# Token mixing: the high and coarse table rows of a group copied to PSUM, and read from there by VectorE's products

## The chip, the cores and the metric

The kernel runs on one core of a Trainium2 chip. The metric is the device time of one execution in microseconds (us), from the first instruction to the last; three runs of the kernel before gave 1238.49, 1238.64 and 1239.0 us, a median of 1238.64 us.

## The reference

The program is a one-layer vision tower: token mixing, then attention, then a routed feed-forward network. The change touches token mixing alone. There, for each of 256 channels h and 64 complex modes n, a kernel over 512 steps is summed, for each of 32 inputs C:

```python
dt = exp(log_dt)
w = -exp(log_w_real) + 1j * w_imag
dtA = w * dt[:, None]                              # h, n
Cm = Cc * (exp(dtA) - 1.0) / w                     # c, h, n
K = einsum('chn,hnl->chl', Cm, exp(dtA[:, :, None] * arange(512)))
h = 2 * K.real                                     # 32, 256, 512
h = h + attention(layernorm(h))
h = h + experts(layernorm(h))
```

## The kernel before

**Tables.** `build_tables` computes powers of `exp(dtA)` once. A step l of 512 is written as l = 128 m + 16 a1 + a0, with m in 0 to 3, a1 in 0 to 7, a0 in 0 to 15. So there are three kinds of table, each 128 partitions (64 modes, real and imaginary part) by rows by 256 channels in SBUF: low rows for a0 (`lo_cos`, `lo_sin`, 16 rows), high rows for a1 (`hi_a`, `hi_b`, 8 rows; `Cm`'s common factor is in them) and coarse rows for m = 1 to 3 (`coarse_a`, `coarse_b`, 3 rows). A row holds the 256 channels next to each other, so two rows of one channel lie 1,024 bytes apart.

**Token mixing.** `mix_tokens` goes over 32 groups g of 8 channels. A group makes, for each channel, a left factor of 128 by 128 (modes by the 128 fine steps) and a right factor of 128 by 128 (modes by 4 coarse steps times 32 inputs), and TensorE multiplies them. The left factor is a sum of two products, q = high a times low cosine and q_part = high b times low sine; TensorE adds the two by accumulating in PSUM. The group's 8 channels are two halves s = 0, 1 of 4, and a half is one bank: 4 channels times two terms are 8 matmuls in fp32, which the trace shows as pairs (16 records). Each half has one `q` and one `q_part` buffer, so TensorE has to be through with half s of a group before the same half of the next group is made.

**Who does what in a group.** Each engine runs its own list in order; semaphores tie them together.

- VectorE: `p_end` (L431: adds the two parts of the right factor), `q_start(0)` and `q_start(1)` (L422: q of both halves), `q_part(1)` (L426: q_part of half 1), and `p_start(g + 1)` (L414: the next group's first part of the right factor, coarse a times input). `p_end` waits for GpSimd's part and for `p_start`; `q_start(s)` waits until TensorE is through with half s of the group before.
- GpSimd: `q_part(g)` (L364: q_part of half 0, after TensorE is through with half 0 of the group before) and `p_part(g + 1)` (L357: coarse b times the exchanged input, after `p_end(g)`).
- ScalarE: `store` (L394: both banks into `h_t`, once TensorE has filled them) and `copy_c` (L388: the inputs as the m = 0 block of the right factor of the group after next).
- TensorE: half 0, then half 1 (L463).
- SyncE's queue: four loads of the inputs `c` (L72), two groups ahead, in two buffers.

The q products read the low rows with a step of 1,024 bytes from one element to the next; the high value beside it is repeated 16 times. The products of the right factor read runs of 32 inputs, and repeat the coarse value over each run. All operands of VectorE and GpSimd here lie in SBUF. The 8 banks of PSUM were one list of tensors for the whole kernel; token mixing used the first four.

After token mixing comes `tower`, which the change doesn't touch except that its 8 banks are allocated after those of token mixing are given back.

Of the kernel before, what the change touches and what calls it, by code (L numbers as in the profile page):

```python
# [14 lines left out]
F32 = mybir.dt.float32  # L15
# [4 lines left out]
ALU = mybir.AluOpType  # L20
# [3 lines left out]
P = 128  # L24
# [51 lines left out]
def build_tables(nc, D, T, sem, c_here):  # L76

    H = D["log_dt"].shape[0]
    N = D["w_imag"].shape[0]
    M = T["coarse_a"].shape[1] + 1  # L80
# [25 lines left out]
    with nc.Block() as block:  # L106
# [14 lines left out]
        @block.gpsimd  # L121
        def _(pool):
            G = nc.gpsimd
            chain = Chain(pool, pool_chain)
            chain.step(G.memset(T["ident"][:], 0.0))
            chain.step(G.affine_select(out=T["ident"][:], in_=T["ident"][:], compare_op=ALU.not_equal, fill=1.0,
                                       base=0, pattern=[[-1, P]], channel_multiplier=1))
            chain.step(G.iota(T["ids_int"][:], pattern=[[1, T["expert_ids"].shape[1]]], base=0, channel_multiplier=0))
            G.tensor_copy(T["ident_b"][:], T["ident"][:]).then_inc(consts_set, 1)
            G.tensor_copy(T["ident16"][:], T["ident"][:]).then_inc(consts_set, 1)  # L130

            pool.wait_ge(inputs_here, 5 * DMA)
# [16 lines left out]
            G.tensor_tensor(T["coarse_a"][:], T["cosine"][:, co, :], T["size"][:, co, :], ALU.mult)  # L149
            G.tensor_tensor(T["coarse_b"][:], T["frac"][:, co, :], T["size"][:, co, :], ALU.mult)  # L150

            def low_cosines(some):
                G.tensor_tensor(T["lo_cos"][:, some, :], T["cosine"][:, some, :], T["size"][:, some, :], ALU.mult)

            pool.wait_ge(waves_ready, 2)
            low_cosines(slice(0, LO_HALF))

            pool.wait_ge(hi_scaled, 1)
            pool.wait_ge(v_known, 1)
            for to, v in (("sin_vi", "vi"), ("sin_vr", "vr")):  # L160
                G.tensor_tensor(T[to], T["frac"][:, hi, :], T[v][:].unsqueeze(1).to_broadcast([P, CO0 - HI0, H]), ALU.mult)\
                    .then_inc(sin_v_ready, 1)
            low_cosines(slice(LO_HALF, FINE_LO))

        @block.vector
        def _(dve):
# [93 lines left out]
            dve.wait_ge(hi_scaled, 1)  # L260
            co = T["cosine"][:, HI0:CO0, :]
            for to, v in (("hi_a", vr), ("hi_b", vi)):
                step(V.tensor_tensor(T[to][:], co, v[:].unsqueeze(1).to_broadcast([P, CO0 - HI0, H]), ALU.mult))
            dve.wait_ge(sin_v_ready, 1)
            V.tensor_tensor(T["hi_a"][:], T["hi_a"][:], T["sin_vi"], ALU.subtract)
            dve.wait_ge(sin_v_ready, 2)
            V.scalar_tensor_tensor(out=T["hi_b"][:], in0=T["hi_b"][:], scalar=-1.0, in1=T["sin_vr"],
                                   op0=ALU.mult, op1=ALU.subtract)

        @block.scalar  # L270
# [25 lines left out]
def mix_tokens(nc, D, T, W, PS, sem, c_here):  # L296
# [2 lines left out]

    H = D["log_dt"].shape[0]  # L300
    N = D["w_imag"].shape[0]
    M = T["coarse_a"].shape[1] + 1
    B = D["c"].shape[3]
    GROUPS = H // GROUP
    HALF = GROUP // 2
    A1 = FINE // FINE_LO

    c_copied = sem("c_copied")
    q_part_ready = sem("q_part_ready")
    p_part_ready = sem("p_part_ready")  # L310
    p_first = sem("p_first")
# [7 lines left out]

        return (g - p) * 2 * DMA + 4 * DMA  # L320

    def fine(table, q):
        return T[table][:, :, bass.ds(q * HALF, HALF)].rearrange("p a h -> p h a")

    def low(table, q):
        return fine(table, q).unsqueeze(2).to_broadcast([P, HALF, A1, FINE_LO])

    def high(table, q):
        return fine(table, q).unsqueeze(3).to_broadcast([P, HALF, A1, FINE_LO])

    def coarse(table, g):
        return T[table][:, :, bass.ds(g * GROUP, GROUP)].unsqueeze(3).to_broadcast([P, M - 1, GROUP, B])

    def over_steps(c):
        return c.unsqueeze(1).to_broadcast([P, M - 1, GROUP, B])

    with nc.Block() as block:

# [11 lines left out]
        def _(pool):  # L350
            G = nc.gpsimd

            def p_part(g, p, first):
                pool.wait_ge(c_here[p], c_count(g, p))
                if not first:
                    pool.wait_ge(p_ready, g)
                G.tensor_tensor(W["p_part"][:], coarse("coarse_b", g), over_steps(T["c"][p][:, 1, :, :]), ALU.mult)\  # L357
                    .then_inc(p_part_ready, 1)

            def q_part(g, first):  # L360

                if not first:
                    pool.wait_ge(products_ready, 2 * g - 1)
                G.tensor_tensor(W["q_part"][0][:], high("hi_b", 2 * g), low("lo_sin", 2 * g), ALU.mult)\  # L364
                    .then_inc(q_part_ready, 1)

            p_part(0, 0, True)
# [40 lines left out]
        def _(dve):  # L408
            V = nc.vector

            def p_start(g, p):

                dve.wait_ge(c_here[p], c_count(g, p))
                V.tensor_tensor(W["p"][p][:, 1:M, :, :], coarse("coarse_a", g), over_steps(T["c"][p][:, 0, :, :]), ALU.mult)\  # L414
                    .then_inc(p_first, 1)

            def group(g, p, first, last):
                def q_start(s):
                    q = 2 * g + s
                    if not first or p:  # L420
                        dve.wait_ge(products_ready, q - 1)
                    V.tensor_tensor(W["q"][s][:], high("hi_a", q), low("lo_cos", q), ALU.mult).then_inc(q_ready, 1)  # L422

                def q_part(s):
                    q = 2 * g + s
                    V.tensor_tensor(W["q_part"][s][:], high("hi_b", q), low("lo_sin", q), ALU.mult).then_inc(q_part_too, 1)  # L426

                def p_end():
                    dve.wait_ge(p_part_ready, g + 1)
                    dve.wait_ge(p_first, g + 1)  # L430
                    V.tensor_tensor(W["p"][p][:, 1:M, :, :], W["p"][p][:, 1:M, :, :], W["p_part"][:], ALU.add)\  # L431
                        .then_inc(p_ready, 1)

                p_end()
                q_start(0)
# [4 lines left out]

            p_start(0, 0)
            group(0, 0, True, False)
            group(1, 1, True, False)
# [610 lines left out]
def build(nc, D, out):  # L1054
# [7 lines left out]
    with ExitStack() as ctx:  # L1062
# [12 lines left out]
        PS = [ctx.enter_context(nc.psum_tensor(f"bank{i}", [P, 512], F32)) for i in range(8)]  # L1075

        with ExitStack() as token_stack:
            HI = FINE // FINE_LO
            T.update(tiles(token_stack, {
                "lo_cos": ([P, FINE_LO, H], F32), "lo_sin": ([P, FINE_LO, H], F32),  # L1080
                "hi_a": ([P, HI, H], F32), "hi_b": ([P, HI, H], F32),
                "coarse_a": ([P, M - 1, H], F32), "coarse_b": ([P, M - 1, H], F32), "quarter": ([P, 1], F32),
                "signed_turn": ([P, 1], F32),
            }))
            T["c"] = [token_stack.enter_context(nc.sbuf_tensor(f"c_{p}", [P, 2, GROUP, B], F32)) for p in range(2)]
            c_here = [sem(f"c_here{p}") for p in range(2)]

# [18 lines left out]
            with ExitStack() as work_stack:  # L1106
# [4 lines left out]
                mix_tokens(nc, D, T, W, PS, sem, c_here)  # L1111
# [48 lines left out]
```

## Time and profile before

| what | value |
|---|---|
| median of three runs | 1238.64 us (1238.49 to 1239.0) |
| profiled execution, its span | 1238.1 us |
| tables, up to the start of token mixing | about 90 us |
| token mixing, 32 groups | from 90.2 to about 326 us |
| tower | from about 326 us to the end |
| busy over the span: TensorE, VectorE, ScalarE, GpSimd | 83%, 84%, 58%, 38% |
| VectorE busy from 90 to 330 us | 230.74 of 240 us |

The shares over the whole span are averages of three stages with different limits; only those from 90 to 330 us speak of the stage that is changed. The profiled execution's span lies 0.5 us below the median. A row of a timeline gives the start, the duration, the engine, the line, the operation, the operands (what is written, then what is read) with shapes, and the number of instructions that are merged in it.

### The profile page before, as it was taken

The page shows a single profiled execution, that of the slowest core. Times are in us where ns is not written, and L with a number is a line of the kernel's source. Part 1 is how long each engine was busy: PE and PEld are TensorE (multiplying, and loading weights), DVE is VectorE, ACT ScalarE, POOL GpSimd, SP SyncE. Part 2 cuts the span into 40 slices and gives each one's busy share as a digit, 9 for nine tenths or more (in the row PEclk, how much of TensorE's full clock was granted, in tenths as well). Part 3 has the DMA queues.
Part 4 walks back from the last instruction along what each step waited for, and adds up shares of the span by engine and source line. Part 5 has one row for each costly group of instructions (what it writes and reads, how often), then busy time and mean ns, then how long its engine had stood idle before and what let it go on. Part 6 is the DMA issues. An engine that isn't in the chain of part 4 may idle for free.

```text
span 1238.1 us, 22742 instructions
## 1 busy us (share of the span) xinstructions
PE 1024.9 (83%) x6818; PEld 622.6 (50%) x6912; DVE 1042.0 (84%) x2359; ACT 716.0 (58%) x1159; POOL 466.8 (38%) x618
## 2 busy tenths in 40 slices
PE   0006665666579999999999999999999999999997
PEld 0006565655435555555555555555555555555553
DVE  8999999999557888788888888888888788888885
ACT  6302333323456776677767666776776677667753
POOL 1675556455542323333223333322233333222321
PEclk9998989889889999999999999999999999999999
DMA  1001111111370000110100001001000110100001
GB/s 30 0 0 35 40 37 34 34 40 37 43 94 27 35 34 34 54 39 34 42 34 34 34 34 59 34 34 42 34 34 34 40 53 34 42 34 34 34 17 43
DMA packets 34417, 45.19 MB, mean 37 GB/s; under 512 B 12640, under 2 KB 22240, under 8 KB 34400
## 3 DMA queue, kind: packets, MB, share of 16 engines
q1 hardware_dynamic: 24912, 41.84, 9.5%
q0 software_dynamic: 9488, 3.15, 2.3%
q8 instruction: 8, 0.13, 0.0%
q14 instruction: 9, 0.07, 0.0%
HBM read 15.09 MB, written 16.78 MB: 26 GB/s over the span
## 4 chain that ended last, share of the span: by engine, by line
PE 50%; ACT 7%; issue 7%; DVE 6%; POOL 3%; POOLq 0%; ACTq 0%; DVEq 0%
PE bank L64 11%; PE bank L729 9%; PE bank L675 5%; PE bank L750 5%; PE bank L677 4%; PE bank L676 4%; PE bank L641 4%; PE bank L643 3%; PE bank L642 3%; ACT yt L816 3%; ACT x_hi L839 2%; DVE stats L910 2%; ACT p_hi L821 2%; POOL scale L598 2%; PE bank L713 1%
## 5 line engine op out<-in xcount | busy, mean ns | idle before, releaser
L463 PE MATMUL bank<-p,q 128*128 128x128 f32 x512 | 116.9, 314 | 175.6 <-DVE q L422 144.4
L729 PE MATMUL bank<-up,yt 128*128 128x512 bf16 x961 | 232.9, 379 | 3.4
L596 POOL TENSOR_SCALAR scale<-moments 128x1 f32<-128x1 f32 x128 | 28.3, 221 | 522.4 <-DVE moments L913 519.5
L463 PEld LDWEIGHTS bank<-p,q 128*128 128x128 f32 x512 | 87.9, 215 | 187.8 <-issue 109.3
L394 ACT ACTIVATE h_t<-bank 128x512 f32 (+1 forms) x64 | 66.7, 1042 | 162.4 <-PE bank L463 162.4
L729 PEld LDWEIGHTS bank<-up,yt 128*128 128x128 f16 x1024 | 98.8, 98 | 99.9 <-DVE hidden L970 0.6
L970 DVE SCALAR_TENSOR_TENSOR hidden<-bank,gates,silu 128x128 bf16<-128x128 f32 x512 | 140.7, 343 | 1.6 <-ACT silu L826 1.5
L821 ACT ACTIVATE p_hi<-bank 128x512 f16<-128x512 f32 x128 | 76.1, 594 | 83.5 <-PE bank L64 79.4
L750 PE MATMUL bank<-down,hidden_t 128*128 128x512 bf16 x481 | 116.0, 382 | 3.4 <-DVE hidden_t L978 1.7
L463 PE MATMUL bank<-p,q_part 128*128 128x128 f32 x512 | 110.0, 300 | 0.0
L826 ACT ACTIVATE silu<-bank 128x512 f32<-128x512 f32 x128 | 76.3, 596 | 55.8 <-PE bank L729 55.4
L422 DVE TENSOR_TENSOR q<-hi_a,lo_cos 128x512 f32 (+1 forms) x64 | 104.5, 1669 | 0.4
L930 DVE TENSOR_TENSOR p_lo<-bank,p_hi 128x512 f16<-128x512 f32 x128 | 88.3, 690 | 18.1 <-ACT p_hi L821 17.0
L641 PE MATMUL bank<-x_hi 128*128 128x512 f16 x256 | 98.4, 384 | 2.2 <-ACT probs L811 1.2
L675 PE MATMUL bank<-p_hi,xt_hi 128*128 128x512 f16 x256 | 98.0, 383 | 2.6 <-ACT x_hi L839 0.5
L811 ACT ACTIVATE probs<-bank,neg_max 128x512 f32<-128x512 f32 x128 | 86.7, 679 | 19.9 <-DVE neg_max L917 19.9
L642 PE MATMUL bank<-x_lo,x_hi 128*128 128x512 f16 x256 | 97.8, 382 | 0.0
L643 PE MATMUL bank<-x_hi,x_lo 128*128 128x512 f16 x256 | 97.8, 382 | 0.0
L917 DVE TENSOR_REDUCE neg_max<-bank 128x1 f32<-128x512 f32 x128 | 87.8, 686 | 11.8 <-PE bank L643 10.4
L677 PE MATMUL bank<-p_hi,xt_lo 128*128 128x512 f16 x256 | 97.5, 381 | 0.0
L676 PE MATMUL bank<-p_lo,xt_hi 128*128 128x512 f16 x256 | 97.5, 381 | 0.0
L983 DVE TENSOR_TENSOR h_t<-bank,h_t 128x512 f32 (+1 forms) x64 | 43.9, 686 | 58.5 <-PE bank L677 58.5
(152 smaller groups left out, 2313.9 us busy)
## 6 DMA issues: line engine op xcount, KB each, us to landing
out<-h_t SPq DMA_DIRECT2D x64, 256.0 KB, 2.0
h<-h_t SPq DMA_DIRECT2D x31, 512.0 KB, 2.9
c<-in_c SPq DMA_DIRECT2D x128, 64.0 KB, 2.2
up<-in_w POOLq DMA_DIRECT2D x16, 128.0 KB, 4.3
down<-in_w POOLq DMA_DIRECT2D x1, 1024.0 KB, 10.6
h_t<-in_log_dt SPq DMA_DIRECT2D x1, 128.0 KB, 2.9
h_t<-in_w_imag SPq DMA_DIRECT2D x2, 64.0 KB, 2.5
h_t<-in_log_w_real SPq DMA_DIRECT2D x2, 64.0 KB, 2.4
```

Source lines behind the costliest of these rows:

```text
L64: return nc.tensor.matmul(out, in_, ident, is_transpose=True, start=start, stop=stop, skip_group_check=True)
L422: V.tensor_tensor(W["q"][s][:], high("hi_a", q), low("lo_cos", q), ALU.mult).then_inc(q_ready, 1)
L463: last = nc.tensor.matmul(PS[2 * p + s][:, h * P:(h + 1) * P], W[term][s][:, h, :, :].rearrange("p a1 a0 -> p (a1 a0)"), W["p"][p][:, :, s ...
L641: mm(bank, hi[:, rows], hi, start=(c == 0), stop=False)
L642: mm(bank, hi[:, rows], lo, start=False, stop=False)
L643: last = mm(bank, lo[:, rows], hi, start=False, stop=(c == HC - 1))
L675: mm(A[c][:], hi, W["p_hi"][:, j, :], start=(j == 0), stop=False)
L676: mm(A[c][:], hi, W["p_lo"][:, j, :], start=False, stop=False)
L677: last = mm(A[c][:], lo, W["p_hi"][:, j, :], start=False, stop=(j == LC - 1))
L729: last = mm(F[2 * half + w][:], W["yt"][:, c, 0, k, :], W["up"][:, k, half, w, :], start=(k == 0), stop=(k == LC - 1))
L750: last = mm(O_BANK[:], W["hidden_t"][:, c, e, :], W["down"][:, e, :], start=(e == 0), stop=(e == E - 1))
L970: last = V.scalar_tensor_tensor(out=W["hidden"][:, c, half * HALF + e, :], in0=F[2 * half + 1][:, e * P:(e + 1) * P], scalar=W["gates"][:, ...
```

## The change

- `hi_a`, `hi_b` and `coarse_a` become three views of one SBUF tile `high` of 19 rows (8 + 8 + 3). `coarse_b` stays as it was. The table stage writes the same values with the same instructions.
- PSUM during token mixing: four banks `mix0` to `mix3` for the products, two banks `stage0` and `stage1`, and a two-bank tensor `turned`.
- ScalarE gets one instruction per group, `put_stage(g)`: it copies the 19 rows of the group's 8 channels (152 elements per partition) into `stage[g % 2]`, after VectorE's last read of that buffer (`q_part_too`, two groups back). In ScalarE's list it stands ahead of `store`.
- `q_start` and `q_part` of VectorE read the high value from `stage` instead of from SBUF; `p_start` reads the coarse value from `stage` and writes `turned` in PSUM instead of `p` in SBUF; `p_end` reads `turned` and `p_part` and writes `p`. Every VectorE product so has one operand in PSUM and one in SBUF.
- GpSimd's two products read SBUF as before (`kept_high`, `kept_coarse`).
- Waits: `p_start` also waits for `staged` and for `p_ready` of the group before; `p_end` waits until TensorE is through with the group two back, whose `p` buffer it now is the first to overwrite.

```diff
+    def stage(p):
+        return W["stage"][p][:, 0:ROWS * GROUP].rearrange("p (a h) -> p a h", a=ROWS)
+    def staged_high(p, first, s):
+        return stage(p)[:, first:first + A1, s * HALF:(s + 1) * HALF].rearrange("p a h -> p h a")\
+            .unsqueeze(3).to_broadcast([P, HALF, A1, FINE_LO])
+    def staged_coarse(p):
+        return stage(p)[:, 2 * A1:ROWS, :].unsqueeze(3).to_broadcast([P, M - 1, GROUP, B])
+    turned = W["turned"][:, 0:(M - 1) * GROUP * B].rearrange("p (m h b) -> p m h b", m=M - 1, h=GROUP)
...
+            def put_stage(g, p, first):
+                if not first:
+                    act.wait_ge(q_part_too, g - 1)
+                S.activation(stage(p), T["high"][:, :, bass.ds(g * GROUP, GROUP)], ACT.Copy).then_inc(staged, 1)
...
+            put_stage(0, 0, True)
+            put_stage(1, 1, True)
             copy_c(0, 0, True)
             copy_c(1, 1, True)
             with act.Fori(0, GROUPS // 2 - 1) as i:
                 for p in range(2):
+                    put_stage(2 * i + p + 2, p, False)
                     store(2 * i + p, p)
                     copy_c(2 * i + p + 2, p, False)
...
             def p_start(g, p):
                 dve.wait_ge(c_here[p], c_count(g, p))
-                V.tensor_tensor(W["p"][p][:, 1:M, :, :], coarse("coarse_a", g), over_steps(T["c"][p][:, 0, :, :]), ALU.mult)\
+                dve.wait_ge(staged, g + 1)
+                if not (isinstance(g, int) and g == 0):
+                    dve.wait_ge(p_ready, g)
+                V.tensor_tensor(turned, staged_coarse(p), over_steps(T["c"][p][:, 0, :, :]), ALU.mult)\
                     .then_inc(p_first, 1)
...
-                    if not first or p:
+                    if not first:
                         dve.wait_ge(products_ready, q - 1)
-                    V.tensor_tensor(W["q"][s][:], high("hi_a", q), low("lo_cos", q), ALU.mult).then_inc(q_ready, 1)
+                    V.tensor_tensor(W["q"][s][:], staged_high(p, 0, s), low("lo_cos", q), ALU.mult).then_inc(q_ready, 1)
...
-                    V.tensor_tensor(W["q_part"][s][:], high("hi_b", q), low("lo_sin", q), ALU.mult).then_inc(q_part_too, 1)
+                    V.tensor_tensor(W["q_part"][s][:], staged_high(p, A1, s), low("lo_sin", q), ALU.mult)\
+                        .then_inc(q_part_too, 1)
...
-                    V.tensor_tensor(W["p"][p][:, 1:M, :, :], W["p"][p][:, 1:M, :, :], W["p_part"][:], ALU.add)\
-                        .then_inc(p_ready, 1)
+                    if not first:
+                        dve.wait_ge(products_ready, 2 * g - 2)
+                    V.tensor_tensor(W["p"][p][:, 1:M, :, :], turned, W["p_part"][:], ALU.add).then_inc(p_ready, 1)
```

## Rows read from the trace of the kernel before

**Rows 1.** Windows, one stretch: PE, PEld, DVE, ACT, POOL busy; granted clock; DMA.

```profile
90.00:330.00 240.00, 150.82 (x1032) 138.25 (x1032) 230.74 (x164) 74.37 (x97) 131.71 (x68) 0.91 0.12 33
```

**Rows 2.** Groups of instructions by line: busy us, mean ns | idle before.

```profile
L422 DVE TENSOR_TENSOR q<-hi_a,lo_cos 128x512 f32 (+1 forms) x64 | 104.5, 1669 | 0.4
...
L414 DVE TENSOR_TENSOR p<-coarse_a,c 128x768 f32<-128x768 f32 x32 | 60.2, 1882 | 0.3 <-PEq L106 0.3
L431 DVE TENSOR_TENSOR p<-p,p_part 128x768 f32<-128x768 f32 x32 | 38.7, 1210 | 3.3
```

**Rows 3.** VectorE's timeline over one group in the loop, and the next group's start.

```profile
202.66 0.96 DVE L431 TENSOR_TENSOR p<-p,p_part 128x768 f32<-128x768 f32 x1
203.54 3.32 DVE L422 TENSOR_TENSOR q<-hi_a,lo_cos 128x512 f32 x2
...
207.73 2.14 DVE L414 TENSOR_TENSOR p<-coarse_a,c 128x768 f32<-128x768 f32 x1
209.97 0.96 DVE L431 TENSOR_TENSOR p<-p,p_part 128x768 f32<-128x768 f32 x1
```

**Rows 4.** GpSimd's timeline over the same group.

```profile
203.87 2.06 POOL L357 TENSOR_TENSOR p_part<-coarse_b,c 128x768 f32<-128x768 f32 x1 [2.13 <-DVE p L431]
206.96 2.10 POOL L364 TENSOR_TENSOR q_part<-hi_b,lo_sin 128x512 f32 x1 [1.02 <-PE bank L463]
```

**Rows 5.** GpSimd's two products: shortest, median and longest, ns.

```profile
L357 POOL TENSOR_TENSOR p_part<-coarse_b,c x32: 1478/2122/2167, 90.2 to 313.0; 128x768 f32<-128x768 f32 x32
...
L364 POOL TENSOR_TENSOR q_part<-hi_b,lo_sin x32: 1362/2084/2977, 91.7 to 316.1; 128x512 f32 x28, 128x512 f32<-128x512 f32 x4
```

**Rows 6.** VectorE's timeline where GpSimd had nothing running: late in the loop, last group.

```profile
301.55 1.06 DVE L426 TENSOR_TENSOR q_part<-hi_b,lo_sin 128x512 f32 x1
302.52 0.96 DVE L414 TENSOR_TENSOR p<-coarse_a,c 128x768 f32<-128x768 f32 x1
303.58 1.95 DVE L431 TENSOR_TENSOR p<-p,p_part 128x768 f32<-128x768 f32 x1
...
319.19 0.96 DVE L431 TENSOR_TENSOR p<-p,p_part 128x768 f32<-128x768 f32 x1
320.07 2.01 DVE L422 TENSOR_TENSOR q<-hi_a,lo_cos 128x512 f32<-128x512 f32 x2
321.99 1.07 DVE L426 TENSOR_TENSOR q_part<-hi_b,lo_sin 128x512 f32<-128x512 f32 x1
```

**Rows 7.** The tower: GpSimd's and VectorE's timelines at one moment.

```profile
602.33 1.15 POOL L609 TENSOR_TENSOR x_lo<-whole,x_hi 128x512 f16<-128x512 f32 x1
...
602.84 0.68 DVE L983 TENSOR_TENSOR h_t<-bank,h_t 128x512 f32 x1
```

**Rows 8.** Two lines of the tower, VectorE and GpSimd: shortest, median, longest, ns.

```profile
L983 DVE TENSOR_TENSOR h_t<-bank,h_t x64: 676/691/693, 358.5 to 1208.5; 128x512 f32 x56, 128x512 f32<-128x512 f32 x8
...
L619 POOL TENSOR_TENSOR y_lo<-whole,y_hi x64: 1150/1156/1163, 364.5 to 1213.6; 128x512 f16<-128x512 f32 x64
```

**Rows 9.** VectorE's timeline in the table stage: a product of 256 elements, all in SBUF.

```profile
55.96 0.42 DVE L236 TENSOR_TENSOR h_t<-h_t 128x256 f32<-128x256 f32 x1
```

**Rows 10.** TensorE's timeline: first product of all and the second's start; one product later.

```profile
95.77 0.77 PE L463 MATMUL bank<-p,q 128*128 128x128 f32 x2 [95.77 <-DVE q L422]
...
99.31 0.63 PE L463 MATMUL bank<-p,q 128*128 128x128 f32 x2
...
200.74 0.48 PE L463 MATMUL bank<-p,q 128*128 128x128 f32 x2 [1.28 <-ACT h_t L394]
...
202.40 0.39 PE L463 MATMUL bank<-p,q_part 128*128 128x128 f32 x2
204.72 0.48 PE L463 MATMUL bank<-p,q 128*128 128x128 f32 x2 [1.93 <-DVE q L422]
```

**Rows 11.** ScalarE's copies in token mixing, shortest, median, longest, ns.

```profile
L394 ACT ACTIVATE h_t<-bank x64: 1024/1039/1080, 99.7 to 325.4; 128x512 f32 x60, 128x512 f32<-128x512 f32 x4
...
L388 ACT ACTIVATE p<-c x32: 400/418/433, 90.2 to 313.0; 128x256 f32<-128x256 f32 x32
```

**Rows 12.** SyncE's loads of one group, in the timeline of all engines.

```profile
303.66 2.41 SPq L72 DMA_DIRECT2D c<-in_c  x4
```

More of the change, by code:

```diff
@@ L79, in build_tables @@
     N = D["w_imag"].shape[0]
-    M = T["coarse_a"].shape[1] + 1
+    M = T["coarse_b"].shape[1] + 1
     POWERS = [a0 for a0 in range(FINE_LO)] + [FINE_LO * a1 for a1 in range(FINE // FINE_LO)] \
@@ L148, in _ @@
             co = slice(CO0, ALL)
-            G.tensor_tensor(T["coarse_a"][:], T["cosine"][:, co, :], T["size"][:, co, :], ALU.mult)
+            G.tensor_tensor(T["coarse_a"], T["cosine"][:, co, :], T["size"][:, co, :], ALU.mult)
             G.tensor_tensor(T["coarse_b"][:], T["frac"][:, co, :], T["size"][:, co, :], ALU.mult)
@@ L262, in _ @@
             for to, v in (("hi_a", vr), ("hi_b", vi)):
-                step(V.tensor_tensor(T[to][:], co, v[:].unsqueeze(1).to_broadcast([P, CO0 - HI0, H]), ALU.mult))
+                step(V.tensor_tensor(T[to], co, v[:].unsqueeze(1).to_broadcast([P, CO0 - HI0, H]), ALU.mult))
             dve.wait_ge(sin_v_ready, 1)
-            V.tensor_tensor(T["hi_a"][:], T["hi_a"][:], T["sin_vi"], ALU.subtract)
+            V.tensor_tensor(T["hi_a"], T["hi_a"], T["sin_vi"], ALU.subtract)
             dve.wait_ge(sin_v_ready, 2)
-            V.scalar_tensor_tensor(out=T["hi_b"][:], in0=T["hi_b"][:], scalar=-1.0, in1=T["sin_vr"],
+            V.scalar_tensor_tensor(out=T["hi_b"], in0=T["hi_b"], scalar=-1.0, in1=T["sin_vr"],
                                    op0=ALU.mult, op1=ALU.subtract)
@@ L301, in mix_tokens @@
     N = D["w_imag"].shape[0]
-    M = T["coarse_a"].shape[1] + 1
+    M = T["coarse_b"].shape[1] + 1
     B = D["c"].shape[3]
@@ L306, in mix_tokens @@
     A1 = FINE // FINE_LO
+    ROWS = 2 * A1 + M - 1
     c_copied = sem("c_copied")
+    staged = sem("staged")
     q_part_ready = sem("q_part_ready")
@@ L320, in c_count, with kept_high, kept_coarse @@
         return (g - p) * 2 * DMA + 4 * DMA
-    def fine(table, q):
-        return T[table][:, :, bass.ds(q * HALF, HALF)].rearrange("p a h -> p h a")
     def low(table, q):
[L326 to L332, printed above, removed]
+        fine = T[table][:, :, bass.ds(q * HALF, HALF)].rearrange("p a h -> p h a")
+        return fine.unsqueeze(2).to_broadcast([P, HALF, A1, FINE_LO])
+    def kept_high(q):
+        return T["hi_b"][:, :, bass.ds(q * HALF, HALF)].rearrange("p a h -> p h a")\
+            .unsqueeze(3).to_broadcast([P, HALF, A1, FINE_LO])
[3 more added lines that the diff above has]
+        return stage(p)[:, first:first + A1, s * HALF:(s + 1) * HALF].rearrange("p a h -> p h a")\
+            .unsqueeze(3).to_broadcast([P, HALF, A1, FINE_LO])
+    def staged_coarse(p):
+        return stage(p)[:, 2 * A1:ROWS, :].unsqueeze(3).to_broadcast([P, M - 1, GROUP, B])
+    def kept_coarse(g):
+        return T["coarse_b"][:, :, bass.ds(g * GROUP, GROUP)].unsqueeze(3).to_broadcast([P, M - 1, GROUP, B])
     def over_steps(c):
         return c.unsqueeze(1).to_broadcast([P, M - 1, GROUP, B])
+    turned = W["turned"][:, 0:(M - 1) * GROUP * B].rearrange("p (m h b) -> p m h b", m=M - 1, h=GROUP)
     with nc.Block() as block:
@@ L356, in p_part @@
                     pool.wait_ge(p_ready, g)
-                G.tensor_tensor(W["p_part"][:], coarse("coarse_b", g), over_steps(T["c"][p][:, 1, :, :]), ALU.mult)\
+                G.tensor_tensor(W["p_part"][:], kept_coarse(g), over_steps(T["c"][p][:, 1, :, :]), ALU.mult)\
                     .then_inc(p_part_ready, 1)
@@ L363, in q_part @@
                     pool.wait_ge(products_ready, 2 * g - 1)
-                G.tensor_tensor(W["q_part"][0][:], high("hi_b", 2 * g), low("lo_sin", 2 * g), ALU.mult)\
+                G.tensor_tensor(W["q_part"][0][:], kept_high(2 * g), low("lo_sin", 2 * g), ALU.mult)\
                     .then_inc(q_part_ready, 1)
@@ L442, in _ @@
             group(0, 0, True, False)
-            group(1, 1, True, False)
+            group(1, 1, False, False)
             with dve.Fori(1, GROUPS // 2 - 1) as i:
@@ L1074, in build @@
         })
-        PS = [ctx.enter_context(nc.psum_tensor(f"bank{i}", [P, 512], F32)) for i in range(8)]
         with ExitStack() as token_stack:
@@ L1080, in build @@
                 "lo_cos": ([P, FINE_LO, H], F32), "lo_sin": ([P, FINE_LO, H], F32),
-                "hi_a": ([P, HI, H], F32), "hi_b": ([P, HI, H], F32),
-                "coarse_a": ([P, M - 1, H], F32), "coarse_b": ([P, M - 1, H], F32), "quarter": ([P, 1], F32),
+                "high": ([P, 2 * HI + M - 1, H], F32), "coarse_b": ([P, M - 1, H], F32), "quarter": ([P, 1], F32),
                 "signed_turn": ([P, 1], F32),
             }))
+            T["hi_a"] = T["high"][:, 0:HI, :]
+            T["hi_b"] = T["high"][:, HI:2 * HI, :]
+            T["coarse_a"] = T["high"][:, 2 * HI:2 * HI + M - 1, :]
             T["c"] = [token_stack.enter_context(nc.sbuf_tensor(f"c_{p}", [P, 2, GROUP, B], F32)) for p in range(2)]
@@ L1110, in build @@
                 W["p_part"] = work_stack.enter_context(nc.sbuf_tensor("p_part", [P, M - 1, GROUP, B], F32))
-                mix_tokens(nc, D, T, W, PS, sem, c_here)
+                with ExitStack() as mix_psum:
+                    PS = [mix_psum.enter_context(nc.psum_tensor(f"mix{i}", [P, 512], F32)) for i in range(4)]
+                    W["stage"] = [mix_psum.enter_context(nc.psum_tensor(f"stage{i}", [P, 512], F32)) for i in range(2)]
+                    W["turned"] = mix_psum.enter_context(nc.psum_tensor("turned", [P, 1024], F32))
+                    mix_tokens(nc, D, T, W, PS, sem, c_here)
+        PS = [ctx.enter_context(nc.psum_tensor(f"bank{i}", [P, 512], F32)) for i in range(8)]
         with ExitStack() as tower_stack:
```

## Prediction

> **What bounds the kernel now.** I began with the busy shares of the stage that is changed, not with those of the whole span. Over token mixing VectorE is busy 230.74 of 240 us, TensorE 150.82, GpSimd 131.71 and ScalarE 74.37 [rows 1]: VectorE sets the pace, and nothing there waits for long. So the question is what its busy time consists of. The groups by line say that the same instruction has very different durations: q 1,669 ns on average, the first part of the right factor 1,882 ns, the sum 1,210 ns, while VectorE's idle time before all of them adds up to about 4 us [rows 2]. In the timeline of one group the sum of the right factor starts at 202.66 and again at 209.97: a group takes 7.31 us. In it the two q together take 3.32 us and the first part 2.14 us [rows 3].
>
> GpSimd's timeline shows where the excess lies [rows 4]. Its q_part ends at 206.96 + 2.10 = 209.06; VectorE's first part, in flight since 207.73, ends at 209.87, 0.81 us behind it. GpSimd's p_part ends at 205.93, and VectorE's second q, whose duration alone is about 1.04 us, ends at 206.86, 0.93 us behind it. Where GpSimd has nothing running, the first part takes 0.96 us, the sum 0.96 us, and two q together 2.01 us [rows 6]. So of two instructions that read two SBUF operands each on these two engines, one waits until the other has ended, and its wait is booked as busy time. GpSimd pays as well: its products take 1.48 and 1.36 us at the shortest and over 2 us at the median [rows 5].
>
> **What the wait costs.** From the groups by line: q 104.5 us against 64 x 1.005 = 64.3, so 40.2; the first part 60.2 against 32 x 0.95 = 30.4, so 29.8; the sum 38.7 against 32 x 0.96 = 30.7, so 8.0 [rows 2, 6]. Together 78 us. From starts to starts where nothing is in the way: q_part to first part 0.97, first part to sum 1.06, sum to q 0.88, the two q 1.92 [rows 6]: together 4.82 us a group (0.88 is 320.07 less 319.19).
>
> **Is the wait gone with one operand in PSUM?** The tower has the case. At 602.33 GpSimd starts a product that reads two SBUF tensors and ends at 603.48; VectorE's sum of a PSUM bank and an SBUF row runs inside it, from 602.84, in 0.68 us, and the GpSimd one takes 1.15 us [rows 7]. Over the whole tower the two kinds never stray: 676 to 693 ns, and 1,150 to 1,163 ns [rows 8]. So such a pair doesn't hold each other up; I take the whole 78 us as removed, from VectorE and at GpSimd too.
>
> **What a PSUM operand costs.** VectorE with both operands in SBUF takes 0.42 us for 256 elements [rows 9] and 0.96 us for 768 [rows 6]; the line between them gives 0.69 us for 512, and the row with one operand in PSUM is 0.691 us [rows 8]. So a dense PSUM operand costs nothing more, and I take 0. The Trainium skill says otherwise ("VectorE: DVE Perf Modes", the TRN2 errata): 120 fixed cycles from PSUM against 58 from SBUF, at 0.96 GHz 65 ns more an instruction. By it the five instructions of 32 groups would cost an estimated 10 us more, and the sum below would end near 1,174 us; the rows above show no such difference.
>
> The q products need 1.04 us where a dense 512 takes 0.69. Their low operand steps from row to row of its table, and it stays in SBUF; the high value is repeated 16 times. I keep 1.04. The price of a stepped element is thus 0.35 us over 512, and the bounds are: the step ceases to matter when the operands come from different memories (0.69), or the PSUM operand adds as much again (1.39). No row has VectorE writing PSUM, as the first part now does; its bounds are 0 and the same 0.35 us, and I take 0, since a read of PSUM costs 0.
>
> **ScalarE's copy.** 152 elements a group. A copy of 256 takes 0.42 us [rows 11], so 0.3 to 0.45 us, 32 times: some 12 us on an engine that is idle two thirds of the stage [rows 1]. Behind it in ScalarE's list stand the stores and the copy of the inputs. It waits for VectorE's q_part of the group, which in a frame that starts with the sum is over at 0.88 + 1.92 + 1.04 = 3.84 us; copy and two stores (1.04 each, the second after the second product's end near 6.1) and the input copy end near 7.6, 2.8 us into the next group's frame. TensorE wants that input copy a whole group later, the banks two groups later, and the staged rows are wanted about one group after they are written. So all this is hidden while ScalarE's list, about 0.4 + 2.08 + 0.42 = 2.9 us a group, is shorter than the frame. Only the very first copy is not: VectorE's first product now waits for it, 0.35 us and a signal of about 0.1, so 0.45 us once.
>
> **Other waits.** The sum now waits for TensorE's group two back, whose last product ended about 3.5 us before it is asked: 0. `p_ready` of the group before is VectorE's own, 3 us old: 0. SyncE issues a group's four loads in 2.41 us [rows 12], one group in 4.82: it keeps up, and they are asked for two groups ahead; its share is free unless a group fell below 2.4 us.
>
> **What is late next.** A product of TensorE spans 200.74 to 202.40 + 0.39 = 202.79, so 2.05 us, two of them 4.1 us a group [rows 10]. In the new frame the first would run from about 2.1 to 4.15, the second from 4.1 (q_part's end and 0.24) to 6.1. VectorE wants the second one's buffer for its second q at 4.82 + 0.88 + 0.96 = 6.66: half a microsecond of slack. GpSimd makes the next q_part after the first product, 4.2 to 5.6, and it is wanted at 6.7. So VectorE stays the bound, but narrowly, and at the lower clock it doesn't: the first product of all took 95.77 to 99.31, 3.54 us, at 1.2 GHz by its pace [rows 10], two of them 7.08 us against 4.82. That was hidden under 7.31 us; now it costs 2.26 us a group. At the start it is sure: TensorE would begin near 93.9 instead of 95.8, the second q of the second group is ready at 98.4 and its buffer about 100: 1.6 us. Later: the mean granted clock was 0.91, so about 18% of the stage was at 1.2 GHz [rows 1]. If the time share stays, some 4 groups of 32 are slow: 9 us. But the clock fell in a stretch where TensorE sat idle 1.93 us between products [rows 10]; in the new frame its longest rest is under 1 us. Bounds 0 and 9; I take 2, one group.
>
> **The sum.** Before, VectorE's list runs from 90.2 (GpSimd's first product starts there too [rows 5]) to 321.99 + 1.07 = 323.06 [rows 6]: 232.8 us (the 78 us above, 32 x 4.82 = 154.2 and 0.6 of rounding). After: 0.45 + 32 x 4.82 + 0.1 + 1.6 + 2 = 158.4 us. Saved: 74.4 us. Tables before and tower behind are the same instructions. The profiled span is 1238.1, the median 1238.64; I take the difference off the median: 1,164 us.
>
> **The rivals.**
>
> - *TensorE becomes the bound in stretches* at 1.2 GHz. At the old share 9 us instead of 2: 1,171 us; at 1.2 GHz throughout 32 x 2.26 = 72 us, 1,235. For it: half a microsecond of slack. Against: more work in the same time. 0.08.
> - *The step of the low rows stops costing.* Three q products at 0.69: 3 x 0.35 x 32 = 34 us less, 1,130 us; two products of TensorE, whose matmuls follow each other within some 1.8 us, just fit the 3.77 us that are left. Against: ScalarE's stores, with a single source, take 1.04 us for 512 elements too [rows 11], so a stepped operand costs by itself. 0.07.
> - *The PSUM operand is slow to read when it is not contiguous.* The three q products at 1.39: 34 us more, 1,198 us. The staged value changes once in 16 elements, which at the price of a step would be 0.02 us; the rival holds only if the repeats are read anew each time. 0.08. The Trainium skill ("Advanced Engine Details and Errata", Memory Cachelines) gives PSUM lines of 8 bytes, against 16 in SBUF, which points to this rival; no row shows it for VectorE.
> - *The change doesn't do what it says*: VectorE and GpSimd hold each other up all the same. 7.31 us a group and 0.45 once: 1,239 us. Against it stand [rows 7, 8]. 0.03.
> - *Slower*: repeated reads from PSUM cost q so much that the gain is gone. It decides from 74.4 / 96 = 0.78 us on each of the three q products of a group, 1.82 instead of 1.04 us; at twice 1.04 us it is 1,264 us. 0.03.
>
> My forecast has the remaining 0.71.
>
> **How the numbers follow.** The forecast itself reaches from 1,158 (no fall of the clock, no start stall, a little less per product) to 1,180 (0.1 us on each of the five instructions is 16 us). The range goes down to 1,150 and up to 1,190, which takes in the clock's rival and the lower half of the slow read; left out are the fast step, the rest of the slow read, and the two last rivals, under 0.2. About 0.2%, 2.5 us, is what a measurement of this kernel can tell. Faster: 0.71 + 0.08 + 0.07 + 0.08 = 0.94. Same: 0.03. Slower: 0.03.
>
> **What would show it.** VectorE's q near 1.04 us with no second cluster above 2 us, first part and sum at 0.96 us; GpSimd's products at 1.36 and 1.48 us throughout; a group in 4.8 us; the granted clock near 1.0 from about 100 us on; the end of token mixing near 252 us instead of 326. The forecast is wrong if q takes clearly more or less than 1.04 us, if VectorE shows idle time before its second q (then TensorE is the bound), or if its durations still follow GpSimd's ends.

## The result, and the profile after

The changed kernel takes 1163.61 us (median of four runs, 1161.91 to 1163.93) against 1238.59 us before on the same chip: a ratio of 0.9392 with a 95% interval of 0.9378 to 0.9405. The forecast was 1,164 us, faster.

The windows of the changed kernel over token mixing (the counterpart of [rows 1]; busy us and instructions of TensorE, its weight loads, VectorE, ScalarE and GpSimd, then the granted clock):

```profile
90.00:253.00 163.00, 132.34 (x1032) 121.66 (x1032) 150.90 (x163) 83.60 (x128) 92.84 (x66) 1.00 0.17 48
```

ScalarE's last store of the stage ends at 251.0 us instead of 326.4, so the stage lasts 161 us instead of 236. VectorE is still the engine that is nearly always busy, TensorE has gone from 63% to 81% of its window, and the granted clock from 0.91 to 1.00. Durations by line (shortest, median, longest, ns), the counterpart of [rows 2, 5]:

```profile
L447 DVE TENSOR_TENSOR q<-stage,lo_cos x64: 1001/1032/1311, 92.6 to 245.7; 128x512 f32<-128x512 f32 x64
...
L439 DVE TENSOR_TENSOR turned<-stage,c x32: 948/958/972, 90.7 to 242.9; 128x768 f32<-128x768 f32 x32
...
L459 DVE TENSOR_TENSOR p<-turned,p_part x32: 956/957/959, 91.8 to 243.9; 128x768 f32<-128x768 f32 x32
...
L370 POOL TENSOR_TENSOR p_part<-coarse_b,c x32: 1478/1482/1492, 90.3 to 240.3; 128x768 f32<-128x768 f32 x32
...
L377 POOL TENSOR_TENSOR q_part<-high,lo_sin x32: 1377/1383/1475, 91.7 to 243.3; 128x512 f32 x28, 128x512 f32<-128x512 f32 x4
...
L401 ACT ACTIVATE stage<-high x32: 282/301/302, 90.3 to 238.3; 128x152 f32 x30, 128x152 f32<-128x152 f32 x2
```

The second cluster is gone. The first part of the right factor went from 0.94 to 2.28 us in the trace of before:

```profile
L414 DVE TENSOR_TENSOR p<-coarse_a,c x32: 940/2134/2277, 90.2 to 316.9; 128x768 f32<-128x768 f32 x32
```

It now lies between 0.948 and 0.972, and GpSimd's products, over 2 us at the median before, are within 0.12 us of their old minimum throughout. A single q, of 1.31 us, stands out; more on it below. One group on VectorE, and the last two instructions of the kind outside the loop (counterparts of [rows 3, 6]):

```profile
184.44 0.95 DVE L439 TENSOR_TENSOR turned<-stage,c 128x768 f32<-128x768 f32 x1
185.60 0.96 DVE L459 TENSOR_TENSOR p<-turned,p_part 128x768 f32<-128x768 f32 x1 [0.21 <-DVE turned L439]
186.48 1.99 DVE L447 TENSOR_TENSOR q<-stage,lo_cos 128x512 f32<-128x512 f32 x2
188.38 1.04 DVE L451 TENSOR_TENSOR q_part<-stage,lo_sin 128x512 f32<-128x512 f32 x1
189.33 0.96 DVE L439 TENSOR_TENSOR turned<-stage,c 128x768 f32<-128x768 f32 x1
...
242.86 0.96 DVE L439 TENSOR_TENSOR turned<-stage,c 128x768 f32<-128x768 f32 x1
243.92 0.96 DVE L459 TENSOR_TENSOR p<-turned,p_part 128x768 f32<-128x768 f32 x1
```

GpSimd beside it:

```profile
184.99 1.38 POOL L377 TENSOR_TENSOR q_part<-high,lo_sin 128x512 f32 x1 [1.65 <-PE mix L490]
186.81 1.49 POOL L370 TENSOR_TENSOR p_part<-coarse_b,c 128x768 f32<-128x768 f32 x1 [0.44 <-DVE p L459]
```

From first part to first part a group takes 4.89 us (184.44 to 189.33), against 7.31. GpSimd's p_part at 186.81 runs inside the two q from 186.48 to 188.47, and neither is longer for it. One thing is new: inside the loop the sum starts 0.21 us behind the first part's end, outside it 0.10.

### The profile page after: what moved, and what is told of

Its sections match the earlier page's. It is cut to its first block, busy times and chain, and to the rows that moved or that the text cites. A ratio compares the mean times of both kernels' runs of the same rounds, so it can differ in the third digit from the quotient of the medians.

```text
span 1160.1 us, 22865 instructions
## 1 busy us (share of the span) xinstructions
PE 1003.7 (87%) x6818; PEld 605.1 (52%) x6912; DVE 962.6 (83%) x2359; ACT 725.8 (63%) x1191; POOL 428.8 (37%) x618
## 4 chain that ended last, share of the span: by engine, by line
PE 54%; ACT 7%; issue 7%; DVE 6%; POOL 3%; POOLq 0%; ACTq 0%; DVEq 0%
PE bank L64 12%; PE bank L756 10%; PE bank L702 5%; PE bank L777 5%; PE bank L703 5%; PE bank L704 5%; PE bank L668 4%; PE bank L669 4%; PE bank L670 4%; ACT yt L843 3%; ACT x_hi L866 2%; DVE stats L937 2%; ACT p_hi L848 2%; POOL scale L625 2%; PE bank L740 1%
## 5 line engine op out<-in xcount | busy, mean ns | idle before, releaser
L490 PE MATMUL mix<-p,q 128*128 128x128 f32 x512 | 106.1, 289 | 118.7 <-DVE q L447 118.4
L490 PEld LDWEIGHTS mix<-p,q 128*128 128x128 f32 x512 | 78.5, 193 | 129.0 <-issue 126.9
L490 PE MATMUL mix<-p,q_part 128*128 128x128 f32 x512 | 100.0, 277 | 0.0
L668 PE MATMUL bank<-x_hi 128*128 128x512 f16 x256 | 97.6, 381 | 2.2 <-ACT probs L838 1.2
L413 ACT ACTIVATE h_t<-mix 128x512 f32 (+1 forms) x64 | 68.0, 1063 | 34.5 <-PE mix L490 34.3
L866 ACT ACTIVATE whole<-h_t,shift,scale 128x512 f32 (+1 forms) x64 | 52.0, 813 | 57.4 <-POOL shift L628 57.4
```

The lines of the kernel that those rows point to most:

```text
L490: last = nc.tensor.matmul(PS[2 * p + s][:, h * P:(h + 1) * P], W[term][s][:, h, :, :].rearrange("p a1 a0 -> p (a1 a0)"), W["p"][p][:, :, s ...
L668: mm(bank, hi[:, rows], hi, start=(c == 0), stop=False)
```

## The experiments

Each is a variant of the changed kernel, or of the kernel before where that is said. Ratios are to the kernel before on the same chip.

**1. The same staging, in SBUF.** ScalarE copies the same rows at the same places in its list, only the target differs; the first part of the right factor goes back into its SBUF buffer.

```diff
-  W["stage"] = [... nc.psum_tensor(f"stage{i}", [P, 512], F32) ...]
-  W["turned"] = ... nc.psum_tensor("turned", [P, 1024], F32)
+  W["stage"] = [... nc.sbuf_tensor(f"stage{i}", [P, 2 * HI * GROUP + (M - 1) * GROUP], F32) ...]
...
-  V.tensor_tensor(turned, staged_coarse(p), ...)
+  V.tensor_tensor(W["p"][p][:, 1:M, :, :], staged_coarse(p), ...)
...
-  V.tensor_tensor(W["p"][p][:, 1:M, :, :], turned, W["p_part"][:], ALU.add)
+  V.tensor_tensor(W["p"][p][:, 1:M, :, :], W["p"][p][:, 1:M, :, :], W["p_part"][:], ALU.add)
```

> The changed kernel with the staged rows in SBUF instead of PSUM, and the first part of the right factor back in its SBUF buffer. Theory (a VectorE product with two SBUF operands and a GpSimd product wait for each other): the clusters come back, q about 1.67 us on average, GpSimd's products about 2 us, a group 7.3 us, 1,236 to 1,242 us. Rival (the gain comes from the staged rows being compact, or from ScalarE's copy changing the order of work): q stays near 1.03 us, a group 4.9 to 5.5 us, 1,163 to 1,185 us.

Measured 1239.66 us, ratio 1.0005 (0.9996 to 1.0015): nothing is left of the gain. Groups by line (busy us, mean ns):

```profile
L446 DVE TENSOR_TENSOR q<-stage,lo_cos 128x512 f32<-128x512 f32 x64 | 103.2, 1647 | 0.3 <-PE mix L489 0.3
...
L369 POOL TENSOR_TENSOR p_part<-coarse_b,c 128x768 f32<-128x768 f32 x32 | 65.9, 2061 | 64.3 <-DVE p L458 59.7 <-POOLq L106 4.6
L438 DVE TENSOR_TENSOR p<-stage,c 128x768 f32<-128x768 f32 x32 | 61.0, 1905 | 0.7 <-ACT stage L400 0.7
```

Neither the compact rows nor ScalarE's copy brings anything; the memory of the operands does.

**2. The kernel before, with GpSimd nearly quiet.** From the second group on GpSimd's two products are cut down to one element; the rest of their work is left out.

```diff
+  some = slice(None) if first else (slice(None), slice(0, 1), slice(0, 1), slice(0, 1))
-  G.tensor_tensor(W["p_part"][:], coarse("coarse_b", g), over_steps(...), ALU.mult)
+  G.tensor_tensor(W["p_part"][some], coarse("coarse_b", g)[some], over_steps(...)[some], ALU.mult)
...  (q_part likewise)
```

> The kernel before, all in SBUF, with GpSimd's two products of a group cut down to one element from the second group on (that part of the computation is left out). Theory (it is the overlap with GpSimd, not SBUF as such, that makes VectorE's products long): q 1.03 us, first part and sum 0.96 us, a group 4.8 to 5.0 us, 1,158 to 1,168 us. Rival (operands in SBUF are slow by themselves, PSUM is the faster source): durations stay at 1.67 and 1.88 us, 1,225 to 1,240 us.

Measured 1165.19 us, ratio 0.9411 (0.9396 to 0.9427). With every operand in SBUF, VectorE runs nearly as fast as in the changed kernel (q 1,057 ns against 1,031 on average):

```profile
L424 DVE TENSOR_TENSOR q<-hi_a,lo_cos 128x512 f32 (+1 forms) x64 | 65.0, 1057 | 1.3 <-PE bank L465 1.3
...
L416 DVE TENSOR_TENSOR p<-coarse_a,c 128x768 f32<-128x768 f32 x32 | 31.7, 991 | 0.3 <-PEq L106 0.3
L433 DVE TENSOR_TENSOR p<-p,p_part 128x768 f32<-128x768 f32 x32 | 31.6, 989 | 3.3
```

So SBUF operands aren't slow, and PSUM isn't fast: two engines stood in each other's way. With experiment 1 this settles the cause. It is the second read that counts: in the changed kernel the q products still read one operand from SBUF and write their result there, beside GpSimd's p_part, and are not longer for it.

**3 and 4. One half of the change each.** In 3 only the q products read PSUM; in 4 only the right factor's first part and sum use it. The lines are those of the variants.

```diff
  (3) V.tensor_tensor(W["p"][p][:, 1:M, :, :], kept_first(g), ...)      # coarse_a from SBUF
      V.tensor_tensor(W["p"][p][:, 1:M, :, :], W["p"][p][:, 1:M, :, :], W["p_part"][:], ALU.add)
...
  (4) V.tensor_tensor(W["q"][s][:], kept_high(q, "hi_a"), low("lo_cos", q), ALU.mult)
      V.tensor_tensor(W["q_part"][s][:], kept_high(q), low("lo_sin", q), ALU.mult)
```

> The changed kernel with only the q products reading the staged high rows from PSUM; the right factor's first part and sum have both operands in SBUF as before. Theory: GpSimd's p_part runs beside the q products for nothing, but its q_part (started when half 0's product is done) meets the first part and the sum: one wait of about 1.2 us a group is left, a group 5.9 to 6.1 us, 1,196 to 1,206 us; q 1.03 us. Rival (the booked excess of 38 us on first part and sum is all that is left, 40 us gained): 1,198 us, not to be told from this by the time, but then the sum, not only the first part, is long. Second rival (only one side's wait was the bound, so GpSimd's work moves in VectorE's idle time): under 1,180 us.

> The changed kernel with only the right factor's first part and sum on PSUM; the q products read the high rows from SBUF. Theory: GpSimd's p_part waits for the first q and then holds up the second one, about 1.3 us; its q_part waits for VectorE's q_part and then meets nothing: a group 6.0 to 6.3 us, 1,198 to 1,210 us, first part and sum 0.96 us. Rival (both GpSimd products meet the three q products): two waits a group, 7.2 us, 1,230 us and more.

Measured: 3, 1191.51 us, ratio 0.9627 (0.9611 to 0.9644); 4, 1205.10 us, ratio 0.9733 (0.9717 to 0.9749). Timeline of 3, VectorE and GpSimd:

```profile
183.66 0.95 DVE L442 TENSOR_TENSOR p<-high,c 128x768 f32<-128x768 f32 x1
...
184.23 1.63 POOL L380 TENSOR_TENSOR q_part<-high,lo_sin 128x512 f32 x1 [1.59 <-PE mix L493]
...
184.82 1.86 DVE L462 TENSOR_TENSOR p<-p,p_part 128x768 f32<-128x768 f32 x1 [0.21 <-DVE p L442]
```

GpSimd's q_part comes while the first part is running, waits for its end at 184.61, and then holds up the sum, which ends 0.82 us behind it: one wait of 0.9 us, a group of 5.78 us. The mechanism is the one expected; the wait is 0.3 us shorter than the 1.2 us worked out, hence the time 5 us under the range. I put that down to GpSimd's signal, which comes before the first part's end and not after it; no run separates this. Of the first rival's 38 us of excess on first part and sum 29 are left, all but 1 of them on the sum; the second rival, under 1,180 us, didn't happen. In 4 the first part, now with PSUM, runs beside GpSimd's q_part untouched, and the q pair pays 1.3 us:

```profile
183.68 2.08 POOL L377 TENSOR_TENSOR q_part<-high,lo_sin 128x512 f32 x1 [1.04 <-PE mix L490]
...
184.43 0.97 DVE L439 TENSOR_TENSOR turned<-stage,c 128x768 f32<-128x768 f32 x1
...
186.48 3.31 DVE L447 TENSOR_TENSOR q<-high,lo_cos 128x512 f32 x2
```

The halves gain 48 and 34 us, together 82 against the 75 of the whole: each removes one of the two waits of a group, and in 3 the one that is left became shorter as well (0.9 us, against 1.2 on the first part before). The rival of 4, two waits a group and 1,230 us, didn't happen.

**5. Dense low tables.** The low rows are stored channel by channel, so that q's second operand has no step.

```diff
-  "lo_cos": ([P, FINE_LO, H], F32), "lo_sin": ([P, FINE_LO, H], F32),
+  "lo_cos": ([P, H, FINE_LO], F32), "lo_sin": ([P, H, FINE_LO], F32),
...
-  G.tensor_tensor(T["lo_cos"][:, some, :], ...)            # lo_sin likewise
+  G.tensor_tensor(T["lo_cos"][:, :, some].rearrange("p h a -> p a h"), ...)
...
+  return T[table][:, bass.ds(q * HALF, HALF), :].unsqueeze(2).to_broadcast([P, HALF, A1, FINE_LO])
```

> The changed kernel with the low tables stored channel by channel, so that the 16 low values of a channel lie next to each other: the q products read them without a step, the table stage writes them with one. Theory (the step of the low rows costs 0.35 us of 1.03 on each q product, and TensorE has just room): q 0.69 us, GpSimd's q_part 1.15 us, VectorE's group 3.85 us, 34 us less, 3 us more in the table stage: 1,130 to 1,138 us. Rival (TensorE or its chain of buffers becomes the bound): q 0.69 us but VectorE idle before its second q, a group 4.1 to 4.5 us, 1,138 to 1,155 us. Second rival (the step isn't the price): q stays 1.03 us, 1,164 to 1,168 us.

Measured 1144.60 us, ratio 0.9239 (0.9224 to 0.9255): 19 us below the changed kernel, and with 8 the fastest complete kernel here. In the profiles token mixing is 25.3 us shorter; a start that comes 2.7 us later and a tower that takes 5.0 us longer give part of it back. q takes 0.68 us, as the theory said, but the rival is what happened. Timeline of VectorE, then of TensorE:

```profile
181.38 0.96 DVE L458 TENSOR_TENSOR p<-turned,p_part 128x768 f32<-128x768 f32 x1 [0.21 <-PE mix L489]
182.25 0.68 DVE L446 TENSOR_TENSOR q<-stage,lo_cos 128x512 f32<-128x512 f32 x1
183.25 0.69 DVE L446 TENSOR_TENSOR q<-stage,lo_cos 128x512 f32<-128x512 f32 x1 [0.31 <-PE mix L489]
...
185.61 0.96 DVE L458 TENSOR_TENSOR p<-turned,p_part 128x768 f32<-128x768 f32 x1 [0.21 <-DVE turned L438]
...
189.44 0.96 DVE L458 TENSOR_TENSOR p<-turned,p_part 128x768 f32<-128x768 f32 x1 [0.21 <-PE mix L489]
```

```profile
182.68 0.39 PE L489 MATMUL mix<-p,q_part 128*128 128x128 f32 x2
183.06 0.48 PE L489 MATMUL mix<-p,q 128*128 128x128 f32 x2
...
186.51 0.39 PE L489 MATMUL mix<-p,q_part 128*128 128x128 f32 x2
187.30 0.48 PE L489 MATMUL mix<-p,q 128*128 128x128 f32 x2 [0.41 <-DVE q L446]
```

Two groups take 8.06 us, one of 4.23 and one of 3.83; in the longer one VectorE waits 0.31 us before its second q, for TensorE, whose one rest in the two groups is 0.41 us, for VectorE's q. So TensorE works 7.65 of the 8.06 us, 3.83 a group, as much as VectorE's group takes when it doesn't wait; the two wait for each other in turn, and the pace of 4.03 us is above what either needs.

**6. Without the sum's new wait.** The second q of the group before has waited for the same value already.

```diff
-  if not first:
-      dve.wait_ge(products_ready, 2 * g - 2)
   V.tensor_tensor(W["p"][p][:, 1:M, :, :], turned, W["p_part"][:], ALU.add)
```

> The changed kernel without the wait of the sum for TensorE's group two back, which the second q product of the group before has already waited for. Theory (the 0.21 us that the sum starts behind the first part inside the loop, against 0.10 us outside it, is this wait's handling): 0.10 us everywhere, 28 times 0.1 us, 3 us less: 1,160 to 1,162 us. Rival (it is the way of the written PSUM values back to VectorE, or the signal): 0.21 us stays, 1,163 to 1,164 us.

The time is 1162.10 us, ratio 0.9380 (0.9365 to 0.9396), an interval that overlaps the changed kernel's: by the time alone it is inconclusive. The trace isn't:

```profile
187.47 0.95 DVE L439 TENSOR_TENSOR turned<-stage,c 128x768 f32<-128x768 f32 x1
188.53 0.96 DVE L457 TENSOR_TENSOR p<-turned,p_part 128x768 f32<-128x768 f32 x1
```

The gap is 0.11 us inside the loop too, and VectorE's idle time before the sums falls from 6.2 to 3.4 us. So it was the wait's handling, not the way of the values through PSUM. VectorE's list ends 2.8 us earlier than in the changed kernel's profile (244.85 for 247.69), and the tower behind it took 2.7 us longer in the profiles; more on that at the end.

**7 and 8. Dense tables elsewhere.** 7 is the kernel before with dense low tables, 8 is experiment 5 without the wait of 6.

> The kernel before, all operands in SBUF, with the low tables stored channel by channel. Theory (step and mutual wait are separate prices): q alone 0.69 us, but its average still well over that as GpSimd holds it up; a group 6.0 to 6.2 us, 1,198 to 1,206 us. Rival (a wait eats what a shorter product gives): 1,225 to 1,240 us.

> The changed kernel with the dense low tables and without the sum's extra wait. Theory: the two gains add while VectorE is the bound, 3 us below the dense tables alone. Rival (TensorE's chain is the bound there): no difference to the dense tables alone, within 1 us.

7 took 1193.17 us, ratio 0.9633 (0.9617 to 0.9649), 5 us under the range, with a group of 5.74 us: step and mutual wait are separate prices, and the wait does not eat what a shorter product gives. The trace shows where the rest came from; GpSimd's q_part, then VectorE's sum and two q:

```profile
180.87 1.94 POOL L364 TENSOR_TENSOR q_part<-hi_b,lo_sin 128x512 f32 x1 [1.05 <-PE bank L463]
...
181.95 1.68 DVE L431 TENSOR_TENSOR p<-p,p_part 128x768 f32<-128x768 f32 x1
183.55 2.57 DVE L422 TENSOR_TENSOR q<-hi_a,lo_cos 128x512 f32 x2
```

The q_part now holds up the sum, by 0.72 us, and no longer the first part, which it made 1.18 us longer before [rows 3] and which takes 0.95 us here. The three shorter products (1.05 us) and this shorter wait (0.46 us) make up nearly all of the 1.57 us that a group lost; the two q still pay 1.3 us.

8 took 1143.89 us, ratio 0.9239 (0.9224 to 0.9255), by the time no different from 5, as the rival had it. Its sums in the trace:

```profile
179.62 0.96 DVE L456 TENSOR_TENSOR p<-turned,p_part 128x768 f32<-128x768 f32 x1
...
181.58 0.69 DVE L446 TENSOR_TENSOR q<-stage,lo_cos 128x512 f32<-128x512 f32 x1 [0.40 <-PE mix L487]
...
183.84 0.96 DVE L456 TENSOR_TENSOR p<-turned,p_part 128x768 f32<-128x768 f32 x1
...
187.59 0.96 DVE L456 TENSOR_TENSOR p<-turned,p_part 128x768 f32<-128x768 f32 x1
```

The short group takes 3.75 us, 0.1 less than in 5, but the long one still 4.22: there VectorE waits 0.40 us for TensorE instead of 0.31. Two groups take 7.97 us, so about half of the gain arrives, which is too little for the times to show.

**9. Is it TensorE that VectorE waits for?** Experiment 5 with two of a group's sixteen matmuls left out.

```diff
-  for term in ("q", "q_part"):
+  for term in ("q", "q_part") if s == 0 or h < 2 else ("q",):
```

> The changed kernel with the dense low tables, and two of the sixteen matmuls of a group left out (the q_part term of half 1's last two channels, so that part of the computation is missing). Theory (with dense tables TensorE sets the pace: a group takes 4.03 us there, two products of 1.8 us and the signals between the engines): the first part starts every 3.84 us, VectorE doesn't wait before its second q, 32 x 0.19 = 6 us less in token mixing. Rival (GpSimd's order of products or ScalarE's stores set the 4.03 us): a group still 4.0 us and VectorE still waits in every second group. The tower's own length differs by up to 5 us between profiled runs, so the group's length decides, not the sum.

Measured 1138.21 us, ratio 0.9187 (0.9172 to 0.9202), 6 us below experiment 5. VectorE no longer waits before its second q in the loop, and its groups are 3.83 us apart:

```profile
176.44 0.96 DVE L458 TENSOR_TENSOR p<-turned,p_part 128x768 f32<-128x768 f32 x1 [0.21 <-PE mix L489]
177.32 1.28 DVE L446 TENSOR_TENSOR q<-stage,lo_cos 128x512 f32<-128x512 f32 x2
...
180.27 0.96 DVE L458 TENSOR_TENSOR p<-turned,p_part 128x768 f32<-128x768 f32 x1 [0.21 <-PE mix L489]
```

So it was TensorE's work that held VectorE up in experiment 5, and neither GpSimd's order of products nor ScalarE's stores, which are the same here.

## Why the prediction was right

- *The mutual wait, 78 us by durations*: gone from the loop, on both engines. Experiments 1 and 2 show its cause from both sides. The Trainium skill ("SBUF — State Buffer", Who interferes with whom) says that VectorE with two SBUF inputs shares a read interface with GpSimd's reads, and with one SBUF input does not; experiments 1 to 4 agree with it, pair by pair. One pair ahead of the loop is still longer than it should be. In the loop no q of VectorE runs beside a q_part of GpSimd; in the second group one does, for nearly its whole length:

```profile
97.78 1.31 DVE L447 TENSOR_TENSOR q<-stage,lo_cos 128x512 f32<-128x512 f32 x1 [0.25 <-PE mix L490]
...
97.82 1.48 POOL L377 TENSOR_TENSOR q_part<-high,lo_sin 128x512 f32<-128x512 f32 x1 [3.29 <-PE mix L490]
```

The same q takes 1.30 and 1.31 us in experiments 3 and 6, and 0.69 us, without excess, in 5, 8 and 9, where the low rows are read without a step. So two stepped reads at once may cost something even where VectorE has an operand in PSUM; no run isolates it.

- *A PSUM operand at no extra price*: the sum takes 957 ns with an operand in PSUM, and 0.96 us with both in SBUF and nothing in its way [rows 6]; the first part, which also writes PSUM, 958 against 0.96 us. The 10 us that the Trainium skill's fixed costs ("VectorE: DVE Perf Modes", the TRN2 errata) would have added did not come.
- *q at 1.04 us*: 1.03. Both rivals about the step fall: it costs in the new place what it cost in the old (experiment 5 takes it away and finds 0.35 us), and the repeated value in PSUM adds nothing. The smaller lines that the Trainium skill gives PSUM ("Advanced Engine Details and Errata", Memory Cachelines) cost nothing where the value changes once in 16 elements.
- *ScalarE's copy*: 0.30 us a group, hidden; 0.4 us once at the start (VectorE begins at 90.65 instead of 90.24).
- *TensorE at the start, 1.6 us*: it began at 93.99, after no work at all, and its first pairs of matmuls follow each other 0.43 us apart, later ones 0.22 us:

```profile
93.99 0.77 PE L490 MATMUL mix<-p,q 128*128 128x128 f32 x2 [93.99 <-DVE q L447]
...
97.53 0.46 PE L490 MATMUL mix<-p,q 128*128 128x128 f32 x2
97.83 0.39 PE L490 MATMUL mix<-p,q_part 128*128 128x128 f32 x2
```

The granted clock of 93.9 to 97.6 reads 1.00 all the same, so that figure does not tell of this start. VectorE's second group took 6.12 us instead of 4.89, so 1.2 us, of which 0.3 are the long q above.

- *TensorE's clock later, 2 us*: 0. From 97.53 us on every product ran at the quick pace at a granted clock of 1.00, and the rest between products that was 1.93 us [rows 10] is 0.82:

```profile
181.53 0.39 PE L490 MATMUL mix<-p,q_part 128*128 128x128 f32 x2
182.74 0.48 PE L490 MATMUL mix<-p,q 128*128 128x128 f32 x2 [0.82 <-DVE q L447]
```

The prediction's reason for so little, that the clock fell where TensorE sat idle for 1.93 us, is not borne out by that row: it lies in a stretch (180 to 220 us) whose granted clock was 1.00. Such rests recurred through the whole stage, and the clock fell between 108 and 132, 160 and 180, 220 and 240 and 268 and 292 us. Experiment 4, with rests of 0.84 and 1.29 us, shows 1.00, and experiment 1, with groups as long as before, 0.91; so in these runs the clock fell only with the long groups. What brings the fall on is not shown, and nothing in the rows decided between the bounds 0 and 9.

- *Other waits, 0*: wrong by a little. The sum's new wait costs 0.1 us in each of the loop's 28 groups, 2.9 us together: 6.2 us idle before the sums, 3.3 before [rows 2]. The prediction reasoned that what it waits for is long done, which holds, and left out that the wait itself has to be handled.

```profile
L459 DVE TENSOR_TENSOR p<-turned,p_part 128x768 f32<-128x768 f32 x32 | 30.6, 957 | 6.2 <-DVE turned L439 5.8 <-POOL p_part L370 0.2
```

- *The sum*: VectorE's list was to end 158.4 us after 90.2, and ended at 246.65 + 1.04 = 247.69, 157.5 us after: the clock's 2 us too much and the wait's 2.9 us too little nearly cancel, and the rest is a start cheaper by 0.4 us and a group that without the wait takes 4.78 us (experiment 6) instead of 4.82. (The four distances of [rows 6] add up to 4.83, not 4.82: 0.3 us in all.) The gain by the list is 75.4 us, by the medians 75.0. The mechanism and its size were right; that the forecast meets the median within half a microsecond is luck, since errors of 2 and 2.9 us cancel in it.

That TensorE would be next experiments 5 and 9 confirm: 1.05 us off VectorE's group moves the pace by 0.86 us, and then VectorE waits for TensorE in every second group. The rival that put that version at 1,130 us had TensorE's two products "just fit" at 1.8 us each; in experiment 5 they take 3.83 us of a group and not 3.6, so they fill VectorE's whole group, and the two engines wait for each other.

## What to carry to other kernels

When one instruction has two clusters of durations and its engine no idle time, lay the other engine's timeline over it: here the wait of one engine for the other's instruction was booked as busy time, and the idle times before the instructions didn't show it. Before moving an operand, find in the same trace a pair that already has the property wanted, and the price of it; here the tower's sums gave both. Once the wait is gone, work out the slack of the engine behind it, because that bounds the next gain.

## What the runs showed of the hardware that was not expected

- The tower, the same instructions in every run, took between 908.1 us (changed kernel) and 914.9 us (experiment 9) in the profiles, counted from VectorE's first statistics instruction to the end; 910.7 before. Its length goes with the granted clock of its first 33 us in all eleven profiles: 908.1 to 909.3 us in the six at 0.79 (changed kernel, experiments 1 to 4 and 7), 910.7 to 913.4 in the four at 0.74 (before, 5, 6 and 8), 914.9 at 0.69 (9). That the clock is the cause was not tested. So a gain of 3 us in token mixing can be hidden or doubled behind it: in the changed kernel's profiled run, the lowest of the four, 2.6 of the 78.0 us of span come from there.
- A third wait on VectorE's sum, for a value that is worked out inside the loop, costs 0.1 us although the value was reached long ago; with a constant, outside the loop, it costs nothing that shows (0.10 us behind the first part, as with two waits [rows 6]). In VectorE's list it stands behind the wait for the first part, which ends only with the instruction before. `p_start`, which also has three waits in the loop, starts without a gap (at 189.33, while q_part still runs to 189.42). Whether the new wait would be free ahead of the one for the first part was not tried.
- What a step of 1,024 bytes costs: 0.35 us of VectorE's 1.03 for 512 elements read, and 0.27 of GpSimd's 1.38 us (1.11 in experiment 5). Writing the dense low tables, now with a step of 64 bytes, costs about as much per element, once: 4,096 elements take VectorE 7.04 us in experiment 5 instead of 4.42. GpSimd's write of 2,048 elements with the same step costs next to nothing, 6.61 us instead of 6.54.
- ScalarE's copy of the staged rows took 301 ns into PSUM and 329 ns into SBUF (experiment 1).
